# Row softmax in a graph-attention stack: a fourth chain for the scores, with two PSUM banks

## What was changed

Chain c computes the scores once, by rows. A fourth chain n (at the same graph as c) multiplies q and k from their parts as they lie, 32 rows at a time: three products for each of two heads, alternating between the two heads' rows and the two banks of this chain. VectorE scales, masks and takes the row maximum while it writes the scores to SBUF (y_p); ScalarE exponentiates them there and sums each row in the same instruction. TensorE then transposes the probabilities 128 x 128 at a time ("across"), ScalarE copies them back, and the product with v follows; the products with ones, the far scores, the turned maxima, and all DMAs that stacked rows are gone. Banks: a keeps 3; b has 1 instead of 2; c has 2 instead of 3, one of them held by the product with v; n has 2. The order tables are new, and a new table AHEAD puts the first steps of a chain for the next graph at the end of the turn before.

```diff
-LAG = {"a": 0, "b": 1, "c": 2}
+LAG = {"a": 0, "b": 1, "c": 2, "n": 2}
...
-    PAIRS = NG * G // 2
-    s += qk(0) + stack(0) + stack(1) + stack(2) + stack(3)
+    def across(k, half, h):
+        return [("pe", "across", (k, half, h)), ("act", "crossed", (k, half, h))]
+    BLOCKS = 2 * NG
+    s += qk(0)
...
+    for k in range(BLOCKS):
+        for half in range(2):
+            for h in range(G):
+                s += across(k, half, h)
+            s += [("pe", "pv", (k, half))]
+            if half == 0 and k % 2 and k // 2 + 1 < NG:
+                s += qk(k // 2 + 1)
+        if k % 2:
+            g = k // 2
+            s += [("dve", "recip", (g,)), ("pe", "recip_rows", (g,)), ("dve", "weigh", (g,))]
...
+def n_steps(NG):
+    s = []
+    for k in range(2 * NG):
+        for n in range(4):
+            s += [("pe", "near", (k, n // 2, n % 2))]
+            for m in (2 * n, 2 * n + 1):
+                s += [("dve", "near_max", (k, m)), ("act", "prob", (k, m))]
+    return s
+AHEAD = {
+    "pe": {"a": 6, "b": 2, "c": 1, "n": 0},
+    "dve": {"a": 4, "b": 4, "c": 2, "n": 0},
+    "act": {"a": 0, "b": 0, "c": 0, "n": 0},
+    "pool": {"a": 17, "b": 14, "c": 3, "n": 0},
+    "sp": {"a": 0, "b": 1, "c": 0, "n": 0},
+}
...
-        BANKS = {"a": 3, "b": 2, "c": 3}
+        BANKS = {"a": 3, "b": 1, "c": 2, "n": 2}
...
-        ROTATE = {"a": 2, "b": 2, "c": 2}
+        ROTATE = {"a": 2, "b": 1, "c": 1, "n": 2}
...
+                for chain, ahead, e, step, args in order:
+                    graph = turn - LAG[chain] + ahead
+                    loaded = graph + 1 if step.startswith("next_") else graph
+                    if not isinstance(turn, int) or 0 <= graph and loaded < B:
+                        steps[chain + "_" + step](loaded, *args)
+            for t in range(-1 if EARLY else 0, FIRST):
                 run(t)
...
+            def n_prob(b, k, m):
+                g, h, r = k // 2, 2 * (m // 4) + m % 2, (m // 2) % 2
+                act.wait_ge(*after("c_near_max", b, k * 2 * G + m + 1))
+                if k % 2 == 0 and m == 0:
+                    act.wait_ge(*after("c_recip", b, g + 1 - NG))
+                act.activation(y_p[:, m, :], y_p[:, m, :], ACT.Exp, bias=y_negmax[:, k, m:m + 1], scale=-1.0,
+                               accum_out=y_sums[:, g, 2 * (k % 2) + r, h:h + 1]).then_inc(S["c_prob"], 1)
+            def c_crossed(b, k, half, h):
+                act.wait_ge(*filled("c", b, "across", k, half, h))
+                if h == 0:
+                    act.wait_ge(*after("c_pv", b, 2 * k + half))
+                act.activation(y_pt[:, h, :], bank_at("c", "across", k, half, h)[:, :], ACT.Copy).then_inc(S["c_crossed"], 1)
...
+            def n_near(b, k, pair, r):
+                for w in (0, 1):
+                    pe.wait_ge(*emptied("n", b, "near", k, pair, r, w))
+                if k % 2 == 0 and pair == 0 and r == 0:
+                    pe.wait_ge(*after("c_qk_lo", b, k + 2))
+                i = 2 * (k % 2) + r
+                for q, kk in ((0, 2), (0, 3), (1, 2)):
+                    for w in (0, 1):
+                        rows_of = slice(DH * (2 * pair + w), DH * (2 * pair + w + 1))
+                        last = pe.matmul(bank_at("n", "near", k, pair, r, w)[:, :], qk_part[rows_of, q, i * P:(i + 1) * P],
+                                         qk_part[rows_of, kk, :], start=(q == 0 and kk == 2), stop=(q == 1))
+                        if q == 1:
+                            last.then_inc(full("n", "near", k, pair, r, w), 1)
+            def c_across(b, k, half, h):
+                pe.wait_ge(*emptied("c", b, "across", k, half, h))
+                m = 4 * (h // 2) + h % 2
+                if half == 0:
+                    pe.wait_ge(*after("c_prob", b, k * 2 * G + m + 3))
+                for j in (0, 1):
+                    for r in (0, 1):
+                        at = (2 * half + j) * P
+                        last = pe.transpose(bank_at("c", "across", k, half, h)[:, (2 * j + r) * P:(2 * j + r + 1) * P],
+                                            y_p[:, m + 2 * r, at:at + P], ident[:, :])
+                last.then_inc(full("c", "across", k, half, h), 1)
+            def c_pv(b, k, half):
+                g, r = k // 2, k % 2
+                into = bank_at("c", "ctx", g)[:, 2 * r * P:2 * (r + 1) * P]
+                if r == 0 and half == 0:
+                    pe.wait_ge(*emptied("c", b, "ctx", g))
+                    if g == 0:
                         pe.wait_ge(*after("c_v", b, 2))
+                pe.wait_ge(*after("c_crossed", b, cross_tile(k, half, G - 1) + 1))
+                for j in (0, 1):
+                    for h in range(G):
+                        d = (g * G + h) * DH
+                        last = pe.matmul(into[DH * h:DH * (h + 1), :], y_v[:, 2 * half + j, d:d + DH],
+                                         y_pt[:, h, 2 * j * P:2 * (j + 1) * P], start=(half == 0 and j == 0),
+                                         stop=(half == 1 and j == 1))
+                last.then_inc(S["c_pv"], 1)
...
+            def n_near_max(b, k, m):
+                pair, r, w = m // 4, (m // 2) % 2, m % 2
+                dve.wait_ge(*filled("n", b, "near", k, pair, r, w))
                 apart()
+                if r == 0:
+                    if k:
+                        dve.wait_ge(*filled("c", b, "across", k - 1, 1, 2 * pair + w))
+                    else:
+                        dve.wait_ge(*after("c_crossed", b, cross_tile(BLOCKS - 1, 1, 2 * pair + w) + 1 - PER["c_crossed"]))
+                    apart()
+                dve.tensor_tensor_reduce(y_p[:, m, :], mask_n[:, 2 * (k % 2) + r, :], bank_at("n", "near", k, pair, r, w)[:, :],
+                                         -SCALE, -LOWEST, ALU.add, ALU.min, y_negmax[:, k, m:m + 1])\
                     .then_inc(S["c_near_max"], 1)
...
+            def c_weigh(b, g):
                 dve.wait_ge(*filled("c", b, "recip_rows", g))
+                dve.wait_ge(*after("c_pv", b, 4 * (g + 1)))
+                dve.tensor_copy(y_ctx[g], bank_at("c", "recip_rows", g)[:, :]).then_inc(S["c_wide_back"], 1)
+                dve.wait_ge(*after("c_wide_back", b, g + 1))
+                dve.tensor_tensor(y_ctx[g], bank_at("c", "ctx", g)[:, :], y_ctx[g], ALU.mult).then_inc(S["c_ctx"], 1)
```

More of the change, by code:

```diff
@@ L172, in c_steps @@
     return s + [("sp", "store", ())]
-RUNS = {
[6 rows of a table removed]
-    "dve": [1, 0, 1, 1, 1, 1, 0, 1, 0, 2, 1, 2, 0, 3, 8, 1, 0, 2, 1, 0, 1, 0, 1, 1, 0, 1, 1, 0, 1, 2, 1, 0, 2,
[4 rows of a table removed]
-    "act": [2, 0, 1, 1, 1, 2, 3, 1, 1, 0, 2, 2, 1, 0, 1, 3, 1, 0, 5, 0, 1, 1, 2, 0, 2, 0, 1, 1, 0, 6, 0, 1, 0,
[3 rows of a table removed]
-    "pool": [1, 0, 2, 0, 4, 0, 8, 1, 0, 2, 2, 0, 2, 2, 0, 4, 0, 1, 0, 5],
+def n_steps(NG):
[7 more added lines that the diff above has]
+AHEAD = {
[5 rows of a table added]
+}
+RUNS = {
[8 rows of a table added]
+    "dve": [0, 2, 2, 0, 1, 0, 1, 0, 0, 2, 0, 0, 1, 0, 1, 0, 0, 2, 0, 2, 0, 1, 0, 1, 0, 1, 0, 1, 2, 0, 0, 2, 0,
[5 rows of a table added]
+    "act": [3, 1, 1, 0, 2, 0, 1, 0, 2, 1, 0, 0, 3, 0, 1, 0, 0, 1, 0, 0, 1, 2, 0, 0, 2, 0, 1, 0, 0, 1, 0, 0, 2,
[7 rows of a table added]
+    "pool": [1, 0, 2, 0, 0, 4, 0, 0, 4, 1, 0, 0, 4, 4, 0, 0, 8, 4, 1, 0, 0, 1],
+    "sp": [1, 0, 1, 0, 0, 1],
 }
 def engine_order(chains, engine):
-    left = {c: [(c,) + step for step in steps if step[0] == engine] for c, steps in chains.items()}
+    left = {c: [] for c in chains}
+    for c, steps in chains.items():
+        own, n = [step for step in steps if step[0] == engine], AHEAD[engine][c]
+        left[c] = [(c, 0) + step for step in own[n:]] + [(c, 1) + step for step in own[:n]]
     order = []
     for n, count in enumerate(RUNS[engine]):
-        c = "abc"[n % 3]
+        c = "abcn"[n % 4]
         order += left[c][:count]
         left[c] = left[c][count:]
-    return order + left["c"] + left["b"] + left["a"]
+    return order + sorted(left["c"] + left["n"] + left["b"] + left["a"], key=lambda step: step[1])
 def gnn_stack_kernel(nc, x, adj, adj_t, w_heads, a_heads, w_out, a_out, w1, b1, w2, b2, gamma, beta,
@@ L215, in gnn_stack_kernel @@
     NG = HEADS2 // G
-    PAIRS = HEADS2 // 2
+    BLOCKS = 2 * NG
     SCALE = float(DH) ** -0.5
@@ L240, in gnn_stack_kernel @@
         adjt = sb("adjt", [P, NI, N], F32R)
-        ident, ident_b, ones = sb("ident", [P, P]), sb("ident_b", [P, P], BF16), sb("ones", [P, DH])
+        ident = sb("ident", [P, P])
         rows = {n: sb(f"{n}_rows", [P, D]) for n in ("b2", "gamma", "beta", "bo", "b3")}
@@ L320, in gnn_stack_kernel @@
         full_sem = {c: [sem(f"{c}_bank{i}_full") for i in range(n)] for c, n in BANKS.items()}
-        s_stack = [sem(f"c_stack_slot{i}_filled") for i in range(QRING)]
-        STACKED = 6 * 16
         def after(name, b, n):
@@ L342, in b_bank_of, with c_bank_of, n_bank_of @@
             if step in ("rows", "l1_rows"):
-                return [(0, (step, "arow")), (1, (step, "brow"))]
```

(141 more changed lines are left out.)

66 lines of the change are left out of this document (17 added, 49 removed), and 33 rows, old and new, of the table RUNS.

## What the kernel has to compute

```python
h = relu(layernorm(x)); x = x + gat_ffn(h)          # 4 heads, then 1 head, then a feed-forward part: chain "a", start of "b"
h = relu(layernorm(x)); x = x + gat_concat(h)       # rest of chain "b"
h = relu(layernorm(x))                              # from here on: chain "c", "the last layers"
q, k, v = split_heads(h @ Wq.T + bq), split_heads(h @ Wk.T + bk), ...   # 8 heads of 32
scores = where(adj == 0, -inf, q @ k.T / sqrt(32))  # 512 x 512 for each head
x = x + (softmax(scores) @ v) @ Wo.T + bo
h = relu(layernorm(x))
x = x + deg * (h @ Wi.T + b) + adj @ (h @ Wj.T)
```

## The kernel as it stood

| | us |
|---|---|
| time, median of 3 runs | 3280.78 |
| profiled execution: its own time | 3275.81 |
| profiled execution: span of the trace | 3274.0 |
| busy in the span: TensorE (PE), its weight loads (PEld) | 2679.2, 2000.2 |
| busy in the span: VectorE (DVE), ScalarE (ACT), GpSimd (POOL) | 1875.1, 1365.2, 690.7 |
| busy in the 182 us from 1410: PE, DVE, ACT, POOL | 156.95, 111.40, 82.79, 43.10 |
| granted TensorE clock in those 182 us | 0.94 of full speed |

### Profiler output for the unedited kernel

One profiled execution on the slowest core, in us unless ns is written; L12 is line 12 of the kernel. 1 busy time (PEld: TensorE's weight loads), 2 busy tenths in 40 slices (PEclk: granted clock), 3 DMA queues, 4 the chain that ended last, 5 costly groups with the idle time before them and its releaser, 6 DMA issues.

```text
span 3274.0 us, 48101 instructions
## 1 busy us (share of the span) xinstructions
PE 2679.2 (82%) x15179; PEld 2000.2 (61%) x15300; DVE 1875.1 (57%) x5359; ACT 1365.2 (42%) x2633; POOL 690.7 (21%) x554
## 2 busy tenths in 40 slices
PE   1577898989889798879989888978979898897757
PEld 1465667675666667566766657666766757674433
DVE  4445656565666666566666656666565656564332
ACT  1233454534444453544445453444445344442322
POOL 0213122221212221221212222121222223120110
PEclk9889999999999898999989998999989999997867
DMA  3000101111010101101010110101010110101010
GB/s 117 1 7 7 37 17 34 26 28 27 14 41 20 37 17 34 27 13 41 14 37 17 34 27 23 31 15 37 17 41 19 34 27 8 39 14 30 18 35 17
DMA packets 73391, 88.31 MB, mean 27 GB/s; under 512 B 15616, under 2 KB 47360, under 8 KB 73088
## 3 DMA queue, kind: packets, MB, share of 16 engines
q1 hardware_dynamic: 73088, 84.60, 9.7%
HBM read 25.30 MB, written 8.39 MB: 10 GB/s over the span
## 4 chain that ended last, share of the span: by engine, by line
issue 49%; PE 24%; POOL 13%; DVE 7%; ACT 3%; SPq 1%; DMA 1%; POOLq 0%; DVEq 0%; another core or an unknown queue 0%; ACTq 0%
PE a_bank L815 8%; POOL xp L552 5%; PE c_bank L420 3%; PE a_bank L420 2%; PE c_bank L1030 2%; POOL bp L578 1%; POOL bp L557 1%; POOL o_x L573 1%; POOL y_x L589 1%; PE c_bank L951 1%; POOL b_norm_t L545 1%; PE c_bank L1008 1%; POOL o_x L563 1%; SPq L504 1%; ACT b_tile L681 1%
## 5 line engine op out<-in xcount | busy, mean ns | idle before, releaser
L815 PE MATMUL a_bank<-whx,xp 128*128 128x259 f32 x2048 | 537.5, 409 | 61.9 <-DVE wh L1230 28.1
L1325 DVE CUSTOM_DVE_ANT_0 c_bank<-mask_n,c_bank 128x512 f32<-128x512 bf16 x512 | 352.1, 698 | 409.5 <-PE c_bank L951 406.8
L552 POOL TENSOR_TENSOR xp<-xp,mask_t 128x512 f32<-128x512 f32 x256 | 293.2, 1162 | 1320.9 <-DVE xp L1207 1320.9
L815 PEld LDWEIGHTS a_bank<-whx,xp 128*128 128x128 f32 x2048 | 401.8, 203 | 153.8 <-DVE wh L1230 32.9
L734 ACT ACTIVATE yp<-c_bank 128x512 f32<-128x512 f32 x512 | 298.1, 594 | 399.8 <-PE c_bank L967 204.6
L951 PE MATMUL c_bank<-ks,qs 96*128 96x512 f32 x512 | 267.6, 541 | 117.8 <-DMA ks<-qk_part 103.1
L420 PE MATMUL a_bank<-wo_hi,a_fr 128*128 128x258 f32 x1024 | 253.2, 327 | 47.7 <-DVE a_fr L1168 42.1
L965 PE MATMUL c_bank<-qs,ks 98*128 98x512 f32 x512 | 254.4, 508 | 30.2 <-DMA qs<-negm 11.9
L981 PE MATMUL c_bank<-yp,ones 128*32 128x512 f32 x1024 | 260.8, 607 | 4.7 <-issue 4.7
L982 PE MATMUL c_bank<-yp,y_v 128*32 128x512 f32 x1024 | 260.9, 607 | 0.0
L951 PEld LDWEIGHTS c_bank<-ks,qs 96*128 96x128 f32 x512 | 101.1, 206 | 236.4 <-DMA ks<-qk_part 84.7
(11 more groups left out here) (215 smaller groups left out, 5441.9 us busy)
## 6 DMA issues: line engine op xcount, KB each, us to landing
qs<-qk_part SPq DMA_DIRECT2D x384, 64.0 KB, 2.0
ks<-qk_part SPq DMA_DIRECT2D x384, 64.0 KB, 2.0
x_in<-in_x_dram SPq DMA_DIRECT2D x16, 512.0 KB, 3.8
b_tile<-in_x_dram SPq DMA_DIRECT2D x16, 512.0 KB, 3.8
out_dram<-y_x SPq DMA_DIRECT2D x16, 512.0 KB, 2.9
qs<-negm SPq DMA_DIRECT2D x256, 2.0 KB
whx<-in_w_heads_dram SPq DMA_DIRECT2D x2, 512.0 KB, 4.3
yp<-in_adj_dram SPq DMA_DIRECT2D x1, 1024.0 KB, 8.3
```

Of the source, the lines that this page charges most:

```text
L552: pool.tensor_tensor(xp[:, n % XRING, :], xp[:, n % XRING, :], mask_t[:, j, :], ALU.add)\
L815: last = pe.matmul(bank_at("a", "pv", h, i)[:, 0:D + 3], t, whx[:, j, h, 0:D + 3], start=(j == 0), stop=(j == NI - 1))
L1325: dve.tensor_tensor_reduce(tile[:, :], mask_n[:, i, :], tile[:, :], 1.0, LOWEST, ALU.add, ALU.max, max_t[:, (h // 2) % 2, (h % 2) * NI + i ...
```

## Measured

Change in run time: -8.7%.

| | before | after |
|---|---|---|
| time, median, us | 3280.62 | 2996.78 (2991.55 to 3002.17, 4 runs) |
| ratio to before, 95% interval | | 0.9135 (0.9119 to 0.9151) |
| span of the profiled execution, us | 3274.0 | 2995.7 |
| TensorE busy in the span, us | 2679.2 | 2584.4 |
| TensorE not busy in the span, us | 594.8 | 411.3 |

The account below looks back on a forecast made before the run. The prediction took TensorE to bound the kernel: 112 us of work and about 100 us of waits make 212 us off, partly held back for heads not running side by side and in-order queues, giving 3130 us, range 3010 to 3300.

Parts of the forecast that it names:

- TensorE loses about 11 us of work in a turn, less 4 for changes of shape.: TensorE's products in a turn: the new softmax saves about 11 us, some 4 us go to more changes of shape.
- If the two heads' products run side by side, 48 x 0.24 us; one chance in three that they do not.: The 96 score products of 32 rows on TensorE: 11.5 us if two heads' products overlap in the array, otherwise 23 to 31.
- The case that was given one chance in three: Score products on TensorE: the two heads do not run side by side, costing about 180 us; chance one in three.
- the 180 us: Forecast cost, out of the 212 us gain, if the two heads' score products do not run side by side.
- The stacking DMAs vanish (103.1 us).: TensorE's waits for the DMAs that stack rows: all 103.1 us in the whole span go away.
- Half of the 204 us of removed waits comes back.: TensorE's waits for stacking DMAs and chain a's norm: of 204 us removed, half is given back to new waits.
- The new waits that were feared: Waits as b and c rotate on one bank, and scores pass VectorE, ScalarE, TensorE and ScalarE again before v.
- the 60% that had been put: ScalarE's load: it gains about 22 us in a turn and stays under 60% busy.
- Norm steps taken ahead hide most of 101 us.: TensorE's waits for chain a's norm: steps taken ahead should hide most of 132.9 - 31.6 = 101 us.
- 112 us of work and 100 us of waits: The forecast's sum for TensorE over the launch: 16 x 7 = 112 us less work, about 100 us fewer waits, 212 off.

## Review

### Why the prediction was right in its direction and wrong in its size

**The main cause.** The kernel got 284 us faster mainly because TensorE stands still less. Of the 278 us that the profiled span lost, 183.5 are waits, 65 are the lower clock at which TensorE works behind waits, and 30 are less work. In a turn with all chains running, waits fell from 25.2 to 12.6 us, the cost of the clock from 6.9 to 2.0 and the work at full clock from 155.5 to 153.8. With the stacking DMAs alone left out of the old kernel it took 3132.95 us against 3279.26: that is 146 of the 284 us, and shown. What brought the rest is shown in part only. Between the span of that run and the changed kernel's lie 129 us: 72 of waits, 34 of clock and 23 of work, and 57 of the 72 are the wait for chain a's norm, at the place where graphs pass from one chain to the next. The order of steps there matters: with the old order put back there alone, the changed kernel took 3377.56 us, 381 more, but this holds new waits at the single banks too.

**"TensorE loses about 11 us of work in a turn, less 4 for changes of shape."** This step failed by size: 7 us were forecast, 1.7 measured. The old softmax costs 44.3 us in a turn and the new one 38.6, so 5.7 came off in place of 11. The new side was sized too low: the transposes cost 16.3 us where 13 had been put, the score products 14.3 where 11.5, the product with v 8.0 where 7. All other products cost 4.2 us more than before, about the 4 that had been put for changes of shape; whether these are the reason was not tried.

**"If the two heads' products run side by side, 48 x 0.24 us; one chance in three that they do not."** The mechanism was right. With both heads reading the same 32 rows of the array, six products took 1.59 us instead of 0.90, and the kernel 3168.43 us instead of 2996.78. The Trainium skill, "TensorEngine Tiling (Array Packing)", Key Properties, says that different tiles of the array can work in parallel; the trace agrees, 0.90 us against 1.59. Without it the change would have kept only about 110 of its 284 us. The case that was given one chance in three did not come, and a part of the 180 us that it was priced at was held back from the forecast for it.

**"The stacking DMAs vanish (103.1 us)."** Right, and undersized. Leaving them out brought 146 us, because work behind these waits ran at half clock: after one of 5 us, 5.4 us of work at 0.50. In a turn it took away 6.7 us of waits and 1.8 us of clock cost, and 28 us more came in the stretch after the last graph's start (502.2 to 474.5 us).

**"Half of the 204 us of removed waits comes back."** This step failed by size. All of TensorE's idle time in the span fell by 183.5 us, from 594.8 to 411.3, where 100 had been put. The new waits that were feared stayed small: at the single bank of chain b 2.2 us in a turn, while all waits at chain b's banks fell, and on the longer way of the scores through VectorE and ScalarE 23.5 and 10.6 us in the whole span for the copied transposes. ScalarE rose from 42% to 55% busy, under the 60% that had been put.

**"Norm steps taken ahead hide most of 101 us."** Of the 101 us, 57 went, and the reason given was too simple. Taking only the norm ahead in the old kernel gave 3281.57 us, no gain: 84 of the 101 us of that row went to two rows next to it, the waits for chain a's low parts (43.6 to 90.7 us) and for chain c's norm (21.1 to 58.5 us). A row of waits at a place where several chains wait names the last one only.

**Not in the sum at all: the clock.** The forecast put it at nothing, without a reason. It was worth 4.9 us in a turn and 65 us in the span. The forecast had 112 us of work and 100 us of waits, 212 in all, and held 62 of them back. Measured over the span, it was 30 us of work and 183.5 us of waits. These two errors, 82 too much and 84 too little, cancel by luck. What is left of the miss is the clock, 65 us, and the 62 us that were held back.

**What stays open.** Whether the old softmax could have had an order at the passing as good as the new one. Two orders tried on it, with the DMAs left out, took 3120.18 and 3100.37 us, not 2997. The missing 104 us are not divided by any run into the order, the banks and the new softmax; the 381 us of the old order put back cannot do it, as they hold waits at the single banks. That the softmax by rows, whose work comes in 56 pieces of 0.5 to 1.0 us, is what made the good order possible was not tried.

### What to carry to other kernels

Split a turn into waits, cost of the clock and work at full clock before crediting a change with less work: here the busy time of TensorE fell by 6.7 us in a turn, and 4.9 of them were clock. Price a wait of 5 us with the work at half speed behind it, and a wait at a place where several chains meet with the next row, not with its own length. When an order is taken over to other buffers, look again at the buffers: the old order with one bank for each of two chains was slower than the old kernel.

### What was not expected of the hardware

The order in which the six products of two heads are issued made no difference: alternating heads or one head after the other, they took 0.90 us to the next start, and the kernels 2996.78 and 2998.96 us. The products were parted only by putting them on the same rows (1.59 us). The trace names two of the six, the last product of each head, which signals that its bank is full. With one head after the other in the program, these two still start within 0.06 us of each other in all 256 groups; on the same rows they start 0.22 us or more apart. So products of different heads run in pairs even when the three of one head stand ahead of the other's; how TensorE pairs them is left open.
